# Routed expert tiles: one expert number held in a TensorE register in place of two loaded offsets

## The chip, the cores and the metric

The kernel runs on one core of a Trainium2 chip. The metric is the time of one execution on the device in microseconds (us); the number compared is the median of several runs.

## The reference

The program computes one block of a small vision tower. A state-space kernel makes 16 sequences of 256 tokens with 512 features each; a class token is put in front of each, so 257 tokens per sequence. Attention with a residual follows, and then a mixture of experts with a residual. The change is in the last part, of which this is the core:

```python
g = flat @ shared_gate.T
u = flat @ shared_up.T
shared_out = sigmoid(g) * u @ shared_down.T
weights = softmax(flat @ router_w.T)
top_w, top_idx = top_k(weights, 2)
comb = zeros_like(weights).at[rows, top_idx].add(top_w)
ge = einsum('nh,eih->nei', xb, wg)        # bf16, 8 experts, hidden 352
ue = einsum('nh,eih->nei', xb, wu)
de = einsum('nei,ehi->neh', sigmoid(ge) * ue, wd)
routed = (comb[:, :, None] * de).sum(axis=1)
return x + shared_out + routed
```

Each token counts only for its two chosen experts, so the kernel sorts tokens by expert and multiplies only what is needed.

## The kernel before

The phases run one after the other: the state-space kernel, attention, and the experts phase (`phase_experts`). The experts phase has three stages. In the first, per sequence, tokens are normalised and routed, their rows are written in bf16 to memory in a region per expert, and the shared expert is computed for two thirds of the sequences. At its end `list_tiles` on the vector engine (DVE) lists the tiles: a tile is 128 rows of one expert, and there are 72 of them (`ROUTED_TILES`). For each it writes a row of the integer table `tile_table`: where its rows are, and two offsets into the weights, expert x 352 (`HIDDEN`) and expert x 1536 (`HC * FEATURES`). The second stage is the routed one, in which the change lies. The third gathers the results and computes the shared expert for the sequences left.

In the routed stage every engine walks through the 72 tiles in an order written out by hand, and only semaphores connect them. SyncE (SP) reads a tile's rows, four tiles ahead (`read`, L1335 to L1338). TensorE's loop runs over `step`, and each step does four pieces of work, for four different tiles:

- tile `step`: four transposes of the rows into `expert_rows_bank` (L1562); DVE copies them to `expert_rows_t` (L1831);
- tile `step - 1`: eight matmuls of gate and up into `gate_up_routed` (L1573), four for each; ScalarE (ACT) takes the sigmoid (L1659), DVE multiplies (L1845);
- tile `step - 2`: three transposes of the hidden layer (L1583); DVE copies them (L1838, L1840);
- tile `step - 3`: three down matmuls into `expert_out_bank` (L1593); ACT copies the result (L1666), and GpSimd (POOL) sends it to memory (L1438).

Of the kernel before, what the change touches and what calls it, by code (L numbers as in the profile page):

```python
# [19 lines left out]
ALU = mybir.AluOpType  # L20
# [5 lines left out]
FEATURES = 512  # L26
# [6 lines left out]
EXPERTS, HIDDEN, TOPK = 8, 352, 2  # L33
HID_CHUNKS = [(0, 128), (128, 128), (256, 96)]
HC = len(HID_CHUNKS)
# [11 lines left out]
ROUTED_TILES = (TOPK * SEQS * KEYS + EXPERTS * (P - 1)) // P  # L47
# [1114 lines left out]
def phase_experts(nc, outer, arrays, out, resid, c, wt, scratch, shared_in):  # L1162
# [35 lines left out]
    with ExitStack() as ctx:  # L1198
        def sb(name, shape, dt=F32):
            return ctx.enter_context(nc.sbuf_tensor(name, shape, dt))  # L1200

        def sem(name):
            return outer.enter_context(nc.semaphore(name))
# [10 lines left out]
        table = sb("tile_table", [ROUTED_TILES, 4], mybir.dt.int32)  # L1214
# [83 lines left out]
        table_done = sem("table_done")  # L1298
# [24 lines left out]
        with nc.Block() as block:  # L1323
# [130 lines left out]
            def _(pe):  # L1454
# [91 lines left out]
                    if here:  # L1546
                        project_down(t)

                pe.wait_ge(table_done, 3)
                pe.wait_ge(returned_done, 1)  # L1550
                pe.wait_ge(routing_ready, 6)
                pe.wait_ge(base_stored, QT * len(EARLY))
                pe.wait_ge(weights_in, 16 * (2 * KC + HC))
                flat = down[:].rearrange("p e c n -> p (e c n)")
                for step in range(ROUTED_TILES + 3):
                    i = step
                    if i < ROUTED_TILES:
                        pe.wait_ge(rows_read[i % ROWS_AHEAD], 16 * (i // ROWS_AHEAD + 1))
                        if i:
                            pe.wait_ge(rows_t_done, i)  # L1560
                        for k in range(KC):
                            ins = nc.tensor.transpose(rows_bank[:, k * P:(k + 1) * P],  # L1562
                                                      rows_in[:, i % ROWS_AHEAD, k * P:(k + 1) * P], ident_b[:])
                        ins.then_inc(rows_turned_b, 1)
                    i = step - 1
                    if 0 <= i < ROUTED_TILES:
                        first = pe.value_load(table[i:i + 1, 1:2], min_val=0, max_val=(EXPERTS - 1) * HIDDEN)  # L1567
                        pe.wait_ge(rows_t_done, i + 1)
                        if i >= 2:
                            pe.wait_ge(hid_done_b, i - 1)  # L1570
                        for x, w in enumerate((gate, up)):
                            for k in range(KC):
                                ins = nc.tensor.matmul(gu_b[:, i % 2, x, 0:HIDDEN], rows_t[:, i % 2, k, :],  # L1573
                                                       w[:, k, bass.ds(first, HIDDEN)], start=(k == 0),
                                                       stop=(k == KC - 1))
                        ins.then_inc(gu_done_b, 1)
                    i = step - 2
                    if 0 <= i < ROUTED_TILES:
                        pe.wait_ge(hid_done_b, i + 1)
                        if i:  # L1580
                            pe.wait_ge(hid_t_done, i)  # L1581
                        for n, (begin, count) in enumerate(HID_CHUNKS):
                            ins = nc.tensor.transpose(hid_bank[0:count, n * P:(n + 1) * P],  # L1583
                                                      hid_b[:, i % 2, begin:begin + count], ident_b[:])
                        ins.then_inc(hid_turned, 1)
                    i = step - 3
                    if 0 <= i < ROUTED_TILES:
                        start = pe.value_load(table[i:i + 1, 2:3], min_val=0, max_val=(EXPERTS - 1) * HC * FEATURES)  # L1588
                        pe.wait_ge(hid_t_done, i + 1)
                        if i >= 2:  # L1590
                            pe.wait_ge(out_done, i - 1)  # L1591
                        for n, (begin, count) in enumerate(HID_CHUNKS):
                            ins = nc.tensor.matmul(down_bank[:, i % 2, :], hid_t[0:count, i % 2, n, :],  # L1593
                                                   flat[0:count, bass.ds(start + n * FEATURES, FEATURES)],
                                                   start=(n == 0), stop=(n == HC - 1))
                        ins.then_inc(down_done, 1)
# [81 lines left out]
            def _(dve):  # L1678
# [79 lines left out]
                def list_tiles():  # L1758
                    steps = [0]

                    def link(ins):

                        steps[0] += 1
                        ins.then_inc(table_chain, 1)
                        dve.wait_ge(table_chain, steps[0])

                    tiles, last, jump = (by_expert[:, k] for k in range(3))
                    expert, start, offset, held = (of_tile[:, k:k + 1] for k in range(4))
                    listed = slice(0, ROUTED_TILES)
                    dve.wait_ge(counted, 1)  # L1770
                    link(nc.vector.tensor_scalar(tiles, rt[:, 0:EXPERTS], 1.0 / P, (P - 1) / P - 0.5 + 0.5 / P,
                                                 ALU.mult, ALU.add))
                    link(nc.vector.tensor_scalar(tiles, tiles, ROUND, -ROUND, ALU.add, ALU.add))
                    link(nc.vector.tensor_tensor(ahead[:], c["earlier"][:],
                                                 tiles.unsqueeze(1).to_broadcast([P, EXPERTS, EXPERTS]), ALU.mult))
                    link(nc.vector.tensor_reduce(last, ahead[:], AX.X, ALU.add))
                    link(nc.vector.tensor_tensor(last, last, tiles, ALU.add))
                    link(nc.vector.tensor_scalar(reached[:, 0], last, number[:, 0:1], None, ALU.is_le))
                    link(nc.vector.tensor_tensor(reached[:, 1], reached[:, 0], tiles, ALU.mult))
                    link(nc.vector.tensor_reduce(of_tile[:, 0:2], reached[:], AX.X, ALU.add))  # L1780
                    link(nc.vector.tensor_tensor(start, number[:], start, ALU.subtract))
                    link(nc.vector.tensor_scalar(offset, expert, float(REGION), None, ALU.mult))
                    link(nc.vector.scalar_tensor_tensor(offset, start, float(P), offset, ALU.mult, ALU.add))
                    nc.vector.tensor_copy(table[:, 0:1], offset[listed]).then_inc(table_done, 1)
                    link(nc.vector.tensor_scalar(held, expert, EXPERTS - 1.0, None, ALU.min))
                    nc.vector.tensor_scalar(table[:, 1:2], held[listed], float(HIDDEN), None, ALU.mult).then_inc(table_done, 1)
                    nc.vector.tensor_scalar(table[:, 2:3], held[listed], float(HC * FEATURES), None,
                                            ALU.mult).then_inc(table_done, 1)

                    link(nc.vector.tensor_scalar(jump, tiles, float(P), -float(REGION), ALU.mult, ALU.add))  # L1790
                    crossing = [P, QT * TILES * PICKS, EXPERTS - 1]
                    places_of = place_of[:].rearrange("p s k -> p (s k)")
                    link(nc.vector.tensor_tensor(crossed[:], places_of.unsqueeze(2).to_broadcast(crossing),
                                                 region[:, 1:].unsqueeze(1).to_broadcast(crossing), ALU.is_ge))
                    link(nc.vector.tensor_tensor(crossed[:], crossed[:],
                                                 jump[:, 0:EXPERTS - 1].unsqueeze(1).to_broadcast(crossing), ALU.mult))
                    link(nc.vector.tensor_reduce(moved[:], crossed[:], AX.X, ALU.add))
                    nc.vector.tensor_tensor(returned[:].rearrange("p s k -> p (s k)"), moved[:], places_of,
                                            ALU.add).then_inc(returned_done, 1)
# [6 lines left out]
                for t in range(-1, TILES - 1):  # L1806
# [14 lines left out]
                    if coming:  # L1821
                        ln.dve_inv(dve, t + 2, width(t + 2))
                list_tiles()

                for step in range(ROUTED_TILES + 2):
                    i = step
# [6 lines left out]
                    i = step - 2  # L1833
# [8 lines left out]
                    i = step - 1  # L1842
# [144 lines left out]
```

## Time and profile before

| | us |
|---|---|
| median of 3 runs | 1699.62 (1698.29 to 1700.69) |
| profiled execution | 1700.79 |
| its span, first to last instruction | 1698.8 |
| routed stage in it, from the first row transpose to the last result's copy | 1348.5 to 1582.7 |
| late stage, to the end | 1582.7 to 1698.8 |

### The profile page before, as it was taken

The numbers are of one execution on the slowest core, as the hardware profiler recorded it, in microseconds if no ns is written. First come the engines' busy times: TensorE is split into PE (matmuls) and PEld (weight loads), VectorE is DVE, ScalarE is ACT, GpSimd is POOL, SyncE is SP. The second block draws the span as 40 slices with busy tenths as digits, with TensorE's granted clock in tenths as the row PEclk, the third lists the DMA queues.
The fourth block names the chain that finished last, engine by engine and source line by source line (L and its number), as shares of the span: only waits on it lengthen the run. The fifth ranks groups of instructions, "written<-read, shape, count | busy, mean of one in ns | idle before, by whom it ended". The sixth has DMA issues, their size and how long they took to land. (4 is left out here: it accounts for less than half of the span.)

```text
span 1698.8 us, 28627 instructions
## 1 busy us (share of the span) xinstructions
PE 1461.7 (86%) x9829; PEld 1157.4 (68%) x9829; DVE 836.9 (49%) x2081; ACT 678.9 (40%) x1506; POOL 544.3 (32%) x524
## 2 busy tenths in 40 slices
PE   0888878999999999999999857698889888887898
PEld 0878866788888888778788645476667555554565
DVE  7999244444444444445444423345544434333354
ACT  4565245444444445555454312333433233333100
POOL 2877321111111111101110026467666311111564
PEclk9999778999999999999999978799899899999998
DMA  7000697000000000000000007411011222222363
GB/s 207 1 1 1 216 386 274 0 0 0 0 0 0 0 0 0 0 0 0 0 0 1 1 18 155 99 38 44 32 38 38 89 86 84 82 83 74 115 204 124
DMA packets 71692, 105.76 MB, mean 62 GB/s; under 512 B 7824, under 2 KB 56144, under 8 KB 71360
## 3 DMA queue, kind: packets, MB, share of 16 engines
q1 hardware_dynamic: 57872, 69.80, 12.4%
q0 software_dynamic: 13744, 34.94, 7.5%
q8 instruction: 48, 0.79, 0.2%
q14 instruction: 28, 0.23, 0.0%
HBM read 48.79 MB, written 64.59 MB: 67 GB/s over the span
## 5 line engine op out<-in xcount | busy, mean ns | idle before, releaser
L933 ACT ACTIVATE prob<-scores,neg_max 128x257 f32<-128x257 f32 x256 | 119.0, 470 | 231.0 <-DVE neg_max L1016 230.5
L789 PE MATMUL bank<-qkv_input_hi,qk_weights_hi 128*128 128x256 f32 x512 | 160.0, 313 | 2.3 <-DVE qkv_input_lo L1069 1.5
L448 PE MATMUL s4d_acc<-mix,prod_re 128*128 128x128 f32 (+1 forms) x512 | 101.6, 281 | 62.8 <-DVE mix L412 41.8
L789 PE MATMUL bank<-qkv_input_hi,qk_weights_lo 128*128 128x256 f32 x512 | 144.8, 283 | 0.0
L789 PE MATMUL bank<-qkv_input_lo,qk_weights_hi 128*128 128x256 f32 x512 | 144.8, 283 | 0.0
L485 POOL TENSOR_TENSOR ln_pair<-ln_square 128x512 f32<-128x512 f32 (+2 forms) x34 | 42.0, 1237 | 320.2 <-ACT ln_square L507 320.0
L548 POOL TENSOR_TENSOR ln_out<-ln_centred,ln_inv 128x1024 f32<-128x1024 f32 (+1 forms) x17 | 37.8, 2224 | 296.5 <-PE bank L808 266.3
L827 PE MATMUL bank<-feats,attn_w_vo 128*128 128x256 f32 x512 | 123.9, 385 | 4.9 <-ACT values L962 3.7
L448 PEld LDWEIGHTS s4d_acc<-mix,prod_re 128*128 128x128 f32 x512 | 78.7, 194 | 66.5 <-issue 41.7
L789 PEld LDWEIGHTS bank<-qkv_input_hi,qk_weights_hi 128*128 128x128 f32 x512 | 97.3, 190 | 32.5 <-issue 31.7
L1016 DVE TENSOR_REDUCE neg_max<-scores 128x2 f32<-128x514 f32 x128 | 88.5, 692 | 49.8 <-PE scores L707 48.7
L827 PEld LDWEIGHTS bank<-feats,attn_w_vo 128*128 128x128 f32 x512 | 94.7, 190 | 20.6 <-ACT values L962 6.7
L1438 POOL DMA_DIRECT2D expert_out_by_tile<-expert_out x72 | 39.0, 542 | 204.2 <-ACT expert_out L1666 200.1
L450 PE MATMUL s4d_acc<-mix,prod_im 128*128 128x128 f32 (+1 forms) x512 | 100.0, 277 | 0.0
L789 PEld LDWEIGHTS bank<-qkv_input_lo,qk_weights_hi 128*128 128x128 f32 x512 | 97.8, 191 | 0.7
L789 PEld LDWEIGHTS bank<-qkv_input_hi,qk_weights_lo 128*128 128x128 f32 x512 | 97.7, 191 | 0.0
L707 PE MATMUL scores<-keys,queries 64*128 64x257 f32 x512 | 90.7, 431 | 5.2 <-POOL ln_out L548 5.2
L717 PE MATMUL turned<-ident,prob 128*128 128x128 f32 x512 | 78.4, 276 | 14.5 <-DVE prob_cls L1028 14.5
L205 POOL TENSOR_TENSOR mix_part<-coef,blk 128x512 f32<-128x512 f32 x64 | 77.4, 1238 | 26.5 <-DVE blk L395 26.5
L1026 DVE TENSOR_SCALAR prob<-prob,inv_denom 128x256 f32<-128x256 f32 x256 | 83.1, 367 | 4.5
L732 PE MATMUL weighed<-prob_t,values 128*64 128x128 f32 x1024 | 85.0, 285 | 0.0
L1064 DVE SCALAR_TENSOR_TENSOR resid<-bank,bias_out,resid 128x256 f32 (+1 forms) x64 | 31.0, 484 | 107.2 <-PE bank L829 107.2
(278 smaller groups left out, 3592.5 us busy)
## 6 DMA issues: line engine op xcount, KB each, us to landing
expert_rows_by_region<-zeros SPq DMA_DIRECT2D x34, 1024.0 KB, 10.7
expert_rows<-expert_rows_by_region SPq DMA_DIRECT2D x72, 128.0 KB, 2.0
expert_out_by_tile<-expert_out POOLq DMA_DIRECT2D x72, 128.0 KB, 2.0
out<-store SPq DMA_DIRECT2D x32, 256.0 KB, 2.6
coef<-in_x SPq DMA_DIRECT2D x4, 1024.0 KB, 15.4
gate<-in_gate POOLq DMA_DIRECT2D x4, 704.0 KB, 11.0
up<-in_up POOLq DMA_DIRECT2D x4, 704.0 KB, 22.6
kept_normed<-normed_ring SPq DMA_DIRECT2D x5, 512.0 KB, 2.6
```

The lines of the kernel that those rows point to most:

```text
L205: nc.gpsimd.tensor_tensor(mix_part[:, part, half_of(half)], coef[:, part, hs, :].unsqueeze(2).to_broadcast([P, HALF, BLOCKS, SEQS]), blk[: ...
L448: nc.tensor.matmul(out, prod_re[:, half, k].rearrange("p a b -> p (a b)"), moving, start=True, stop=False)
L450: ins = nc.tensor.matmul(out, prod_im[:, half, k].rearrange("p a b -> p (a b)"), moving, start=False, stop=True)
L485: nc.gpsimd.tensor_tensor(self.pair[:, :, 0:w], src[:, 0:2], src[:, 2:4], ALU.add).then_inc(self.pair_done, 1)
L707: ins = nc.tensor.matmul(scores[:, u % 2, hh, 0:KEYS], queries[rows, pair, qt * P:(qt + 1) * P], kt[rows, pair, :], start=True, stop=True)
L717: ins = nc.tensor.transpose(turned[:, hh, k, :], prob[:, u % 2, hh, k * P:(k + 1) * P], c["ident"][:])
L732: ins = nc.tensor.matmul(fsum[rows, qt * P:(qt + 1) * P], v[:, k, head * HEAD_DIM:(head + 1) * HEAD_DIM], prob_t[:, u % 2, hh, k, :], star ...
L789: ins = nc.tensor.matmul(proj[:, query, :], ws[:, which, k, cols], xs[:, k, :], start=(k == 0 and n == 0), stop=(k == KC - 1 and n == 2))
L827: nc.tensor.matmul(proj[:, OUT_SLOT[oc], :], w[WO][:, k, cols], feats[:, k, :], start=(k == 0), stop=False)
L933: nc.scalar.activation(prob[:, u % 2, hh, :], scores[:, u % 2, hh, 0:KEYS], ACT.Exp, bias=neg_max[:, u, hh:hh + 1], accum_out=denom[:, u, ...
L1016: nc.vector.tensor_reduce(neg_max[:, u, :], scores[:, u % 2, :, 0:KEYS], AX.X, ALU.max, negate=True).then_inc(max_done, 1)
L1026: nc.vector.tensor_scalar(prob[:, u % 2, hh, 0:CHANNELS], prob[:, u % 2, hh, 0:CHANNELS], inv_denom[:, u, hh:hh + 1], None, ALU.mult).then ...
```

## The change

TensorE no longer loads two offsets per tile. It loads the expert's number once, keeps it in a register through the steps in which the tile is worked on, and multiplies it there. The load of tile i + 1 stands behind the gate and up matmuls of tile i; that of tile 0 stands ahead of the loop. The table keeps the expert's number in place of the two products.

```diff
-                pe.wait_ge(table_done, 3)
+                pe.wait_ge(table_done, 2)
...
                 flat = down[:].rearrange("p e c n -> p (e c n)")
+                held = {}
+
+                def load_expert(i):
+                    held[i] = pe.value_load(table[i:i + 1, 1:2], min_val=0, max_val=EXPERTS - 1)
+
+                load_expert(0)
                 for step in range(ROUTED_TILES + 3):
...
                     i = step - 1
                     if 0 <= i < ROUTED_TILES:
-                        first = pe.value_load(table[i:i + 1, 1:2], min_val=0, max_val=(EXPERTS - 1) * HIDDEN)
+                        first = held[i] * HIDDEN
                         pe.wait_ge(rows_t_done, i + 1)
...
                         ins.then_inc(gu_done_b, 1)
+                        if i + 1 < ROUTED_TILES:
+                            load_expert(i + 1)
...
                     i = step - 3
                     if 0 <= i < ROUTED_TILES:
-                        start = pe.value_load(table[i:i + 1, 2:3], min_val=0, max_val=(EXPERTS - 1) * HC * FEATURES)
+                        start = held.pop(i) * (HC * FEATURES)
                         pe.wait_ge(hid_t_done, i + 1)
...
                     link(nc.vector.tensor_scalar(held, expert, EXPERTS - 1.0, None, ALU.min))
-                    nc.vector.tensor_scalar(table[:, 1:2], held[listed], float(HIDDEN), None, ALU.mult).then_inc(table_done, 1)
-                    nc.vector.tensor_scalar(table[:, 2:3], held[listed], float(HC * FEATURES), None,
-                                            ALU.mult).then_inc(table_done, 1)
+                    nc.vector.tensor_copy(table[:, 1:2], held[listed]).then_inc(table_done, 1)
```

## Rows read from the trace of the kernel before

**Rows 1.** The page: the chain that ended last, by line, share of the span

```profile
PE gate_up_routed L1573 6%; PE expert_out_bank L1593 3%; PE gate_up_late L1491 2%; PE total_late L1499 2%; PE expert_rows_bank L1562 1%; PE hid_routed_bank L1583 1%; PE total_late L1502 1%; POOL routed_rows L1447 1%; DMA routed_rows<-expert_out_by_tile,returned 0%; PE total L1499 0%; DVE store L1868 0%; DVE store L1871 0%; DVE hid_routed_t L1838 0%; DVE hid_shared L1853 0%; PE total L1502 0%
```

**Rows 2.** Timeline of TensorE: start, length, line, operation, count, [idle before, its cause]

```profile
1498.35 0.39 PE L1562 MATMUL expert_rows_bank<-ident_bf,expert_rows 128*128 128x128 bf16 x4
1498.93 0.77 PE L1573 MATMUL gate_up_routed<-gate,expert_rows_t 128*128 x4 [0.20 <-issue]
1499.54 0.76 PE L1573 MATMUL gate_up_routed<-up,expert_rows_t 128*128 x4
1500.13 0.33 PE L1583 MATMUL hid_routed_bank<-ident_bf,hid_routed 128*128 128x128 bf16 x3
1500.82 0.82 PE L1593 MATMUL expert_out_bank<-down,hid_routed_t 128*128 x3 [0.35 <-issue]
...
1502.07 0.77 PE L1573 MATMUL gate_up_routed<-gate,expert_rows_t 128*128 x4 [0.20 <-issue]
```

**Rows 3.** Waits from 1354.6 to 1572.8: who, for what, total us, times, longest

```profile
PE expert_out_bank L1593 <- issue: 21.1, 60, 0.4
PE gate_up_routed L1573 <- issue: 17.5, 68, 0.5
```

**Rows 4.** Both loads' lines, whole run: ns min/median/max, first and last start us

```profile
L1567 PEldq TENSOR_LOAD <-tile_table x72: 297/306/484, 1349.6 to 1575.8; - x72
L1567 PEldq FUSED_REGOPS  x72: 151/151/165, 1350.1 to 1576.2; - x72
L1567 PEldq SEQ_ASSERT  x72: 18/18/32, 1350.3 to 1576.4; - x72
...
L1588 PEldq TENSOR_LOAD <-tile_table x72: 297/307/672, 1356.4 to 1580.4; - x72
```

**Rows 5.** One tile of TensorE's sequencer, 1501.1 to 1504.4, line by line

```profile
L1560 PEldq EVENT_SEMAPHORE  x2: 51/51/51, 1501.1 to 1504.3; - x2
...
L1567 PEldq TENSOR_LOAD <-tile_table x1: 305/305/305, 1501.2 to 1501.2; - x1
...
L1570 PEldq EVENT_SEMAPHORE  x1: 51/51/51, 1501.9 to 1501.9; - x1
...
L1573 PEldq FUSED_REGOPS  x4: 42/46/46, 1502.0 to 1502.4; - x4
...
L1573 PEldq ALU_OP  x4: 32/32/32, 1502.5 to 1502.8; - x4
...
L1588 PEldq TENSOR_LOAD <-tile_table x1: 307/307/307, 1503.2 to 1503.2; - x1
...
L1591 PEldq EVENT_SEMAPHORE  x1: 51/51/51, 1503.9 to 1503.9; - x1
```

**Rows 6.** Start of the stage: busy us and counts, clock, DMA; sequencer and TensorE rows

```profile
1349.70:1353.10 3.40, 2.92 (x15) 1.60 (x13) 0.42 (x1) 0.04 (x1) 0.00 (x0) 0.50 0.85 278
...
L1567 PEldq TENSOR_LOAD <-tile_table x1: 308/308/308, 1351.5 to 1351.5; - x1
...
L1573 PEldq ALU_OP  x7: 32/32/32, 1351.0 to 1353.0; - x7
...
1353.17 0.76 PE L1573 MATMUL gate_up_routed<-gate,expert_rows_t 128*128 x4
```

**Rows 7.** Busy PE, PEld, DVE, ACT, POOL, clock, DMA share, GB/s; table; SyncE's waits; reads

```profile
1354.58:1500.00 145.42, 117.81 (x825) 74.69 (x823) 58.45 (x184) 47.62 (x91) 24.42 (x45) 1.00 0.27 85
...
L1787 DVE TENSOR_SCALAR tile_table<-tile_columns x1: 140/140/140, 1341.0 to 1341.0; 72x1 int32<-72x1 f32 x1
...
SPq L1338 <- PE expert_rows_bank L1562: 136.9, 65, 2.6
...
expert_rows<-expert_rows_by_region SPq DMA_DIRECT2D x65, 128.0 KB, 2.0
```

**Rows 8.** The chain in order of time, at the stage's end: start us, us, what

```profile
1582.13 0.59 ACT expert_out L1666
...
1583.01 1.97 DMA expert_out_by_tile<-expert_out
```

## The prediction, made before the change was run

> **What bounds the kernel now.** I first read the page's chain of work that ended last: the edited stage is on it, since its gate and up matmuls (L1573) and its down matmuls (L1593) are the two largest lines [rows 1]. The stage makes 72 tiles one after the other, so the question is what sets the time of one tile. Look at the timeline of TensorE over one tile [rows 2]. The gate matmuls of two tiles in a row begin at 1498.93 and 1502.07, 3.14 us apart, and TensorE stands still twice in between: 0.20 us ahead of the gate matmuls and 0.35 us ahead of the down matmuls, both put down to "issue", that is to no other engine. The view of waits says the same of the whole stretch: 17.5 us and 21.1 us of "issue", and little else [rows 3].
>
> "Issue" is TensorE's own sequencer, so I read its instructions next. Both edited places hold a value_load, and each is three instructions: a TENSOR_LOAD of 0.306 us, a FUSED_REGOPS of 0.151 us (the check of the bounds) and a SEQ_ASSERT of 0.018 us, 72 times in each place [rows 4]. One tile of the sequencer, line by line [rows 5]: wait for the row transposes at 1501.1, load 1501.2, wait for gate/up 1501.9, its eight matmuls' register work from about 1502.0 to 1502.8, second load 1503.2, wait for the down matmuls 1503.9, next tile 1504.3. It never stops for long at a wait; it simply takes 3.2 us to get through its list. Over the stage the first loads of 72 tiles start at 1349.6 to 1575.8 [rows 4], 226.2/71 = 3.19 us per tile.
>
> TensorE itself needs less. Ends of matmuls are modelled in the trace, so I go from start to start [rows 2]: eight gate and up matmuls hold it from 1498.93 to 1500.13, 1.20 us; three down matmuls from 1500.82 to 1501.48, 0.66. Four transposes last 0.39 and three 0.33, so one more is worth 0.06: 0.24 and 0.18. The sum is 2.28 us. So the stage is bound by the sequencer at 3.19 us, with TensorE's own 2.28 us a floor beneath it.
>
> **The change part by part.** *The second load goes.* From the start of a load to the sequencer's next instruction it is 1501.2 to 1501.9, and 1503.2 to 1503.9 [rows 5]. The three instructions alone are 0.306 + 0.151 + 0.018 = 0.475 us [rows 4]; the steps between them are seen only in tenths, and 0.7 is rounded up as likely as down. I take 0.65 us, with 0.475 and 0.75 as its bounds. All of it lies on the path, since the sequencer is what the stage waits for: 72 x 0.65 = 46.8 us.
>
> [...]
>
> *The first load moves.* It is now issued behind the gate and up matmuls of the tile ahead, not in front of its own. This hides nothing by itself as long as the sequencer is the bound: its list still holds one load of 0.65 us. New list per tile: 3.19 - 0.65 = 2.54 us, still above TensorE's 2.28. What changes is which matmuls wait: with no load between the row transposes and gate/up, the sequencer is ahead of TensorE when it reaches the new load, and the idle time is all ahead of the hidden transposes, about 2.54 - 2.28 = 0.26 us per tile, instead of 0.55 in two places. For this the sequencer has to be able to run ahead, past matmuls that have not begun. [...]
>
> *The products.* Expert times 352 and expert times 1536 are now formed by the sequencer. Before, every gate and down matmul has one FUSED_REGOPS ahead of it and every up matmul one ALU_OP of 0.032 us [rows 5]. The trace does not show how the multiplication will be expressed. Lower bound: it joins the FUSED_REGOPS that is there, whose 42 and 46 ns in [rows 5] suggest some 4 ns for one operation more; 7 x 4 = 28 ns per tile, 2.0 us in all. Upper bound: an instruction of its own at each of the eleven addresses. Such an instruction costs 0.032 us and a step to the next of about (0.65 - 0.475)/3 = 0.06, together 0.09 us; 11 x 0.09 = 0.99 us per tile. [...]
>
> *What surrounds it.* The load of tile 0 now stands ahead of the first transpose; it is the same load as before, moved. The vector engine makes two columns of the table and not three, one operation less of 0.14 us [rows 7] at 1341.0. It is worth nothing: the stage's first transpose comes only at 1348.5, behind waits for results made later. Without that cover it would be 0.14 us once. The SyncE queue keeps its own load and its reads. It is released by the transposes and waited 136.9 us in the stretch, over 2 us per tile; a read lands 2.0 us after issue and is issued four tiles ahead [rows 7]. The other engines are busy 40%, 33% and 17% (58.45, 47.62 and 24.42 of 145.42 us), so at 2.54 us per tile they come to about 50%, 41% and 21% [rows 7]. The waits behind which a new stall could stand are on work one whole tile old. After the last tile the chain goes through one copy (0.59) and one transfer (1.97) to the gathers as before [rows 8]; the late stage starts earlier and keeps its length.
>
> Sum: 46.8 - 2.0 = 44.8 us off. The profiled execution took 1700.79 us, 1.17 above the median of 1699.62; 1700.79 - 44.8 = 1656.0, and on the median 1654.8. I say 1655.
>
> **The rivals.** (a) *The products get an instruction each per section*, two per tile: 0.18 x 72 = 13.0 us given back, gain 33.8, time 1665.8. For it: the trace shows no such product. Against it: the packed FUSED_REGOPS. (b) *The load behind gate/up is not overlapped.* If it starts only when TensorE has begun its last up matmul, each tile costs TensorE's 2.28 plus the load's 0.65 plus 0.1 to issue the next, 3.03 us: gain (3.19 - 3.03) x 72 = 12 us, 1688. Against it stand [rows 6]. (c) *Something else becomes the bound between 2.54 and 3.19*, most likely the transfers, which carry 128 KB in and out per tile: at 85 GB/s now, 107 then, while 278 GB/s were reached at the start of the stage [rows 6, 7]. A gain of 20 to 40, 1660 to 1680. (d) *More is gained.* The tile in [rows 2] took 3.14 and the mean is 3.19; the extra 0.05 is in odd pauses of the sequencer. If they went with the instructions, 72 x 0.05 = 3.6 more; with the block at its upper bound of 0.75, 7 more: 1648 to 1651. (e) *Slower.* The products are formed anew, each as an instruction of its own, at every one of eleven addresses, on the sequencer: 0.99 - 0.65 = 0.34 us more per tile, 24.5 us, 1724. It decides from 0.65/0.09 = 7.2 such instructions per tile; seven would leave no change (1698.2).
>
> **How the numbers follow.** Forecast 0.74; (a) 0.10; (b) 0.05; (c) 0.04; (d) 0.03; (e) 0.04, of which 0.01 for no change. A measurement of this kernel can tell 0.2%, 3.4 us, from no change. Faster by more: 0.96; within: 0.01; slower: 0.03. The forecast's own bounds are the block (0.60 to 0.70 by the tenths, +-3.6 us) and the products (0 to 4). For 8 in 10 I take 1650 to 1667, which holds the forecast, (a) and part of (c) and (d).
>
> **What would show it.** TENSOR_LOAD x72 on TensorE's sequencer in place of 144; the start-to-start time of a tile 2.5 to 2.6 us; no "issue" ahead of the gate matmuls and the down matmuls beyond 0.1; idle time of about 0.3 ahead of the hidden transposes (L1583 before), put down to "issue"; FUSED_REGOPS of 46 to 55 ns and no more register instructions per matmul than now; the granted clock in the stage 1.00 as now [rows 7]. Wrong it would be if the tile takes 2.8 or more with new register instructions in the list (a, e), if the new load starts only after the last up matmul (b), or if the waits name a DMA or another engine ahead of the transposes (c).

## The result and the profile after

The changed kernel takes 1651.01 us in the median of 4 runs (1649.84 to 1653.17), the kernel before 1698.95 (1697.16 to 1700.69, 4 runs). The ratio is 0.9716, with a 95% interval of 0.970 to 0.9732: 48 us faster. The forecast was 1655, in a range of 1650 to 1667: the result lies 1 us inside its lower end. The profiled execution took 1650.26 us, its span 1648.3.

In the changed kernel the load is at L1558, gate and up at L1579, the hidden transposes at L1591, the down matmuls at L1601. First the timeline of TensorE over one tile, which answers to [rows 2].

```profile
1448.91 0.76 PE L1579 MATMUL gate_up_routed<-gate,expert_rows_t 128*128 x4
1449.51 0.76 PE L1579 MATMUL gate_up_routed<-up,expert_rows_t 128*128 x4
1450.29 0.33 PE L1591 MATMUL hid_routed_bank<-ident_bf,hid_routed 128*128 128x128 bf16 x3
1450.51 0.82 PE L1601 MATMUL expert_out_bank<-down,hid_routed_t 128*128 x3
1451.17 0.39 PE L1568 MATMUL expert_rows_bank<-ident_bf,expert_rows 128*128 128x128 bf16 x4
1451.40 0.76 PE L1579 MATMUL gate_up_routed<-gate,expert_rows_t 128*128 x4
```

Gate follows gate after 2.49 us, where it was 3.14. Both pauses of before are gone: the down matmuls hold TensorE for 0.66 us and the transposes follow, gate/up begin 0.23 us after the transposes did. The pause now stands behind the up matmuls, where the sequencer works on the load: up begins at 1449.51 and its four matmuls are worth 0.60, but the hidden transposes begin at 1450.29, 0.18 later than they could, and the down matmuls some 0.05 later than they could: 0.22 us behind the start of the transposes, where e5 shows 0.17.

The view of waits, 1351 to 1526, says it for the whole stage (who, for what, total us, times, longest). It answers to [rows 3]:

```profile
PEld hid_routed_bank L1591 <- issue: 26.2, 69, 0.6
```

The 26.2 us are 0.38 per tile, seen by the weight loads, which begin ahead of their matmuls (at 1450.26 ahead of 1450.29 in this tile); the "issue" ahead of gate/up has left the list, and of that ahead of the down matmuls 0.8 us remain, in four waits.

The sequencer, whole run (ns min/median/max, first and last start), beside [rows 4]. The last row is the wait in front of gate/up, which every tile but the first two has.

```profile
L1558 PEldq TENSOR_LOAD <-tile_table x72: 297/304/487, 1347.3 to 1525.5; - x72
...
L1579 PEldq FUSED_REGOPS  x288: 46/46/51, 1349.1 to 1527.3; - x144
...
L1601 PEldq FUSED_REGOPS  x216: 46/46/46, 1354.5 to 1530.8; - x108
...
L1576 PEldq EVENT_SEMAPHORE  x70: 51/51/51, 1352.7 to 1526.8; - x70
```

The same two kinds of row of the kernel before:

```profile
L1593 PEldq FUSED_REGOPS  x216: 42/46/46, 1357.1 to 1581.4; - x108
...
L1570 PEldq EVENT_SEMAPHORE  x70: 51/51/51, 1355.2 to 1576.5; - x70
```

Two things are to be seen. There are 72 loads in place of 144, and no more register instructions ahead of the matmuls than before: 288 and 216 FUSED_REGOPS, of which the one of 42 ns in each group [rows 5] now takes 46. And the last rows give the time of a tile better than a single pair: 70 starts are 69 tiles, (1576.5 - 1355.2)/69 = 3.207 us before and (1526.8 - 1352.7)/69 = 2.523 us after. The difference, 0.684 us, times 72 is 49 us; the medians differ by 48, so this is the whole gain. I use this number for all kernels below.

The window that answers to [rows 7] (PE, PEld, DVE, ACT, POOL busy, clock, DMA share, GB/s):

```profile
1354.58:1500.00 145.42, 139.99 (x1021) 86.67 (x1042) 73.61 (x232) 60.66 (x116) 30.91 (x57) 1.00 0.33 107
```

TensorE's clock was granted at 1.00, as before; DVE is at 51%, ACT at 42%, POOL at 21%, the transfers at 107 GB/s. The end of the stage is as in [rows 8], one copy and one transfer of 1.97 us, and the copy begins 51.4 us earlier:

```profile
1530.73 0.59 ACT expert_out L1674
```

### The profile page after: what moved, and what is told of

It is laid out like the page before. It is cut to its first block and busy times, and to the rows that moved or that the text cites. A ratio compares the mean times of both kernels' runs of the same rounds, so it can differ in the third digit from the quotient of the medians.

```text
span 1648.3 us, 28385 instructions
## 1 busy us (share of the span) xinstructions
PE 1449.8 (88%) x9805; PEld 1147.5 (70%) x9829; DVE 836.7 (51%) x2080; ACT 679.6 (41%) x1506; POOL 545.0 (33%) x524
## 5 line engine op out<-in xcount | busy, mean ns | idle before, releaser
L1023 DVE RECIPROCAL inv_denom<-denom 128x2 f32<-128x2 f32 x128 | 21.0, 164 | 126.6 <-ACT prob L933 126.6
```

## The experiments

The question is whether the gain is the removed load (theory S: the stage takes as long as the list of TensorE's sequencer) or the new place of the one that stayed, and what the products cost. Each edit is told against the changed kernel or against the one before, and each time against runs of the kernel before on the same chip.

### The place of the load: e1, e2, e8

e1 puts the one load back in front of its own matmuls:

```diff
-                load_expert(0)
...
+                        load_expert(i)
                         first = held[i] * HIDDEN
...
-                        if i + 1 < ROUTED_TILES:
-                            load_expert(i + 1)
```

> The changed kernel, but its one load per tile stands again in front of the tile's own gate and up matmuls; the sequencer's list is as long, only the load's place differs. Theory S (the stage's time is the length of the sequencer's list, the place of a load is free): 2.52 us per tile as in the changed kernel, 1651 us, within 2 us of it, with the idle time moved back ahead of gate/up. Rival P (part of the gain came from hiding the load behind matmuls): the 0.20 us of idle ahead of gate/up come back, 0.20 x 72 = 14 us, 1665 us.

Measured: 1658.12 us, ratio 0.9745 (0.9727 to 0.9764), 2.614 us per tile ((1536.6 - 1356.2)/69). So 42.5 of the 48 us come without the new place. The rest depends on it, which S did not say: 5.4 us by these gains (47.9 - 42.5), 0.091 x 72 = 6.6 us by the time of a tile, 7 us by the two medians, which are of different chips. The intervals of the two ratios just touch (0.970 to 0.9732 and 0.9727 to 0.9764); the tiles tell them apart more clearly. The amount of P (1665) is not met either. Half of the answer is in the rows of e1:

```profile
L1558 PEldq TENSOR_LOAD <-tile_table x72: 299/379/566, 1351.7 to 1535.8; - x72
```

The load itself is longer there: 0.379 us in the median and 0.398 on the mean of 64 of them, against 0.304 and 0.308 in the changed kernel. 0.09 x 72 = 6.5 us, which is all that e1 lacks. The view of waits of e1 also puts 10.9 us ahead of gate/up down to DVE's `hid_routed` (L1849). That is not it: in the timeline this operation ends at 1450.11, and the gate matmuls, which begin only at 1450.37, still had the sequencer's work ahead of them. Why the load is longer is taken up below.

e2 is the kernel before with both loads moved and nothing else:

```diff
+                held = {}
+                def load_offsets(i):
+                    held[i] = (pe.value_load(table[i:i + 1, 1:2], min_val=0, max_val=(EXPERTS - 1) * HIDDEN),
+                               pe.value_load(table[i:i + 1, 2:3], min_val=0, max_val=(EXPERTS - 1) * HC * FEATURES))
+                load_offsets(0)
...
-                        first = pe.value_load(...)
+                        first = held[i][0]
...
                         ins.then_inc(gu_done_b, 1)
+                        if i + 1 < ROUTED_TILES:
+                            load_offsets(i + 1)
...
-                        start = pe.value_load(...)
+                        start = held.pop(i)[1]
```

> The kernel before, both loaded offsets kept, but both loads of a tile moved behind the gate and up matmuls of the tile ahead; no products. Theory S: no change from before, 3.21 us per tile, 1699 us, within 3. Rival P (the place hides a load): the idle 0.20 and 0.35 us per tile go in part, 1660 to 1685 us.

Measured: 1695.73 us, ratio 0.9976 (0.996 to 0.9992), 3.154 us per tile. A move alone is worth some 4 us of the 48. P's 14 to 39 us are excluded. The gain is clear of no change, but its interval (1.4 to 6.8 us) holds S's 3, so S is not refuted by it. In the trace the irregular pauses between the sequencer's instructions are fewer: what they take beyond the usual step is 0.12 us per tile before, 0.09 in the changed kernel and 0.04 in e2. What they are stays open.

e8 moves the changed kernel's load one piece of work on:

```diff
-                        if i + 1 < ROUTED_TILES:
-                            load_expert(i + 1)
...
                         ins.then_inc(hid_turned, 1)
+                    if 0 < step < ROUTED_TILES:
+                        load_expert(step)
```

> The changed kernel with its load behind the hidden transposes (L1591) instead of behind the gate and up matmuls; the list is as long. Theory S with the amendment of e1 (a TENSOR_LOAD takes longer only where it meets a transfer in flight; there 0.40 instead of 0.31 us): 2.52 to 2.55 us per tile, 1651 to 1654 us, the idle time ahead of the down matmuls. Rival P (a load is cheap only behind the long matmuls, dear behind short ones): 1657 us or more with a TENSOR_LOAD of 0.31 us as it is.

Measured: 1654.87 us (1651.18 to 1657.64), ratio 0.9727 (0.9697 to 0.9757). The tile takes 2.529 us, the load 0.304 in the median, and the idle time is now ahead of the down matmuls, 17.9 us of "issue" seen by the weight loads. In the stage e8 is the changed kernel. Its median is 4 us higher, 1 us above what S allows, with an interval that contains the changed kernel's ratio; it would also contain P's 1657, so it is the time of the tile that speaks against P.

### The products: e3 and e6

e3 is the changed kernel with the number loaded twice, at the two old places, so that against before only the products are added:

```diff
+                        load_expert(i)
                         first = held[i] * HIDDEN
...
+                        load_expert(i)
                         start = held.pop(i) * (HC * FEATURES)
```

> The changed kernel with the products, but the expert number is loaded twice per tile, at the two old places; so against before only the products are added. Theory S with packed products: 2 x 0.004 us per tile on the list, 0.6 us in all, 1699 to 1701 us. Rival A (the products cost instructions of their own, hidden in the changed kernel's sum): 0.18 us per tile, 1712 us.

Measured: 1699.57 us, ratio 1.0 (0.9984 to 1.0015), 3.210 us per tile against 3.207. The products cost nothing that can be told from noise (2.6 us either way), and rival (a) of the prediction, 13 us, falls. With it the gain is settled: what e3 lacks of the changed kernel is the one load less, 3.210 - 2.523 = 0.687 us per tile.

e6 gives rival (e) what it asked for, more instructions on the list. The load gets no bounds, and the program then checks them where each address is formed:

```diff
-                    held[i] = pe.value_load(table[i:i + 1, 1:2], min_val=0, max_val=EXPERTS - 1)
+                    held[i] = pe.value_load(table[i:i + 1, 1:2])
```

```profile
L1579 PEldq SEQ_ASSERT  x576: 18/18/28, 1349.2 to 1634.0; - x192
L1579 PEldq FUSED_REGOPS  x360: 37/51/186, 1349.0 to 1633.3; - x180
...
L1601 PEldq FUSED_REGOPS  x432: 37/108/173, 1356.1 to 1638.7; - x144
```

There are 360 and 432 FUSED_REGOPS where 288 and 216 were, four more per tile (11 per tile, with the check at the load 8 before), and at each of the two lines the long ones take 0.173 us (two of them up to 0.186), nearly four times the 0.046 of one that only forms an address. With the step of 0.058 us that follows each of the long ones, four of them are 0.93 us, and the eleven SEQ_ASSERT per tile (x576 at L1579, x216 at L1601) are 0.85 us; less the check of 0.29 us at the load that went, the list grows by 1.49 of the 1.52 us measured. What was expected too low was the price of such a FUSED_REGOPS (0.11) and their number (three). A check is thus dear by itself and not for a wait on the load: here it stands far from any load.

### The price of a load: e5, e7, e4

e5 leaves out the check and nothing else; e7 does the same to both loads of the kernel before.

```diff
-                    held[i] = pe.value_load(table[i:i + 1, 1:2], min_val=0, max_val=EXPERTS - 1)
+                    held[i] = pe.value_load(table[i:i + 1, 1:2]).with_bounds(min_val=0, max_val=EXPERTS - 1)
```

> The changed kernel, the load's check of its bounds left out (FUSED_REGOPS 0.151, SEQ_ASSERT 0.018 and two steps between instructions of about 0.06, 0.29 us per tile); the output is the same. Theory S: the list falls from 2.52 to 2.23 us, below TensorE's own 2.28, so TensorE becomes the bound at 2.28 to 2.32 us per tile: 14 to 17 us faster than the changed kernel, 1634 to 1637 us. Rival C (a transfer or another engine already bounds the changed kernel): no change from it, 1649 to 1652 us.

Measured: 1631.33 us, ratio 0.9591 (0.9573 to 0.961), 2.233 us per tile ((1509.5 - 1355.4)/69), 0.290 less than the changed kernel. At the load's line one row is left, TENSOR_LOAD x72 with 0.305 us in the median: the FUSED_REGOPS of 0.151 and the SEQ_ASSERT of 0.018 there were the check. That is 20 us more gained, and it is the fastest kernel of the study with the reference's output. It is 3 us less than the 1634 expected, as TensorE's own time is not the 2.28 us that I had taken. Nothing but instructions of the sequencer went, so the "issue" ahead of the hidden transposes was its work; in the waits of the stage 26.2 us have become

```profile
PEld hid_routed_bank L1591 <- issue: 0.4, 2, 0.3
```

> The kernel before with both loads in their places, without their checks of the bounds (0.209 + 0.077 = 0.286 us each on the list). Theory S: 3.21 - 0.57 = 2.64 us per tile, 41 us faster than before, 1658 us. If the load's latency were what counts and the check were hidden in it, no change: 1699 us.

Measured: 1659.43 us, ratio 0.9765 (0.9737 to 0.9793), 2.636 us per tile: 3.207 - 2.636 = 0.571, so 0.286 for each check, as S expected. The load proper with its step is the rest of the block, 0.65 - 0.29 = 0.36 us.

e4 has no load on TensorE at all, and constant addresses; tile i takes expert i modulo 8, so its output is not the reference's:

```diff
-                    held[i] = pe.value_load(table[i:i + 1, 1:2], min_val=0, max_val=EXPERTS - 1)
+                    held[i] = i % EXPERTS
```

> The changed kernel without any register load or register work in TensorE's routed loop: tile i takes expert i modulo 8 instead of the table's, so the routed part of the output is another. It gives TensorE's own time. In the run without the check TensorE already shows no idle time at 2.23 us per tile. Theory S: the floor is that same 2.23, so no gain over that run, 1629 to 1632 us. Rival F (the list of the sequencer still costs something there): down to 2.1 us per tile, 1620 us.

Measured: 1628.62 us (1626.77 to 1630.25), ratio 0.9582 (0.9555 to 0.9608). In e4 the lines of gate and up (L1579) and of down (L1601) have no register instruction, where the changed kernel has 288 FUSED_REGOPS and 288 ALU_OP, and 216 FUSED_REGOPS. In both windows, of e4 and then of e5, TensorE is never idle by the profile's measure:

```profile
1354.58:1500.00 145.42, 145.42 (x1174) 95.44 (x1173) 82.77 (x260) 68.13 (x130) 35.31 (x66) 1.00 0.36 118
```

```profile
1354.58:1500.00 145.42, 145.42 (x1172) 96.05 (x1170) 83.41 (x262) 67.68 (x129) 34.34 (x64) 1.00 0.39 127
```

In e4's timeline gate follows gate after 2.24 us (1449.46 and 1451.70). TensorE's own floor is thus the 2.23 us of e5, and what can be gained with these matmuls in this stage ends near 1629 us. The list of e5 comes to the same, 2.523 - 0.29 = 2.23, so e5 alone could not tell which of the two bounds it; e4, which has no such list, can. The transfers carry 127 GB/s without being the bound, which ends rival (c).

### Why the load is longer in front of gate/up: e10, e11, e9

During one load of e1 of 0.381 us, in the window 1449.43 to 1449.83, the DMA view has one queue at work:

```profile
q0 software_dynamic: 31, 0.10, 73.0%
```

This is the transfer of the results. POOL had issued it, as the timeline of POOL in e1 shows (start, length, engine; in brackets the idle time before and who ended it):

```profile
1448.23 0.54 POOL L1438 DMA_DIRECT2D expert_out_by_tile<-expert_out  x1 [2.12 <-ACT expert_out L1672]
```

The issue begins 1.20 us ahead of the load.

e10 is e1 with that sending later, e11 is e1 with the reading of rows later, the other transfer of the stage:

```diff
                     pool.wait_ge(out_done, i + 1)
+                    pool.wait_ge(gu_done_b, min(i + 4, ROUTED_TILES))       # e10
...
                         sp.wait_ge(rows_turned_b, i - ROWS_AHEAD + 1)
+                        sp.wait_ge(gu_done_b, i - ROWS_AHEAD)               # e11
```

> The kernel with its one load in front of gate/up (2.61 us per tile, TENSOR_LOAD 0.398 us on the mean), and POOL sends a tile's result only after the next gate and up matmuls, about 1.2 us later than before. Theory R (the load is slowed by the transfer of the results, whose packets begin while the load runs): TENSOR_LOAD back to 0.31 us, 2.52 us per tile, 1651 us. Rival W (the place in front of gate/up costs by itself, or the read of the rows does it): 0.40 us and 1658 us as before.

> The kernel with its one load in front of gate/up, and SyncE issues the read of a tile's rows only after the next gate and up matmuls, about 1.2 us later. Theory R (the results' transfer slows the load, not the read): TENSOR_LOAD stays near 0.40 us, 2.6 us per tile, 1658 us. Rival W2 (the read slows it): 0.31 us, 1651 us.

Measured: e10 1649.16 us, ratio 0.9711 (0.9695 to 0.9728), 2.528 us per tile; e11 1654.35 us (2 runs), ratio 0.9743 (0.9723 to 0.9764), 2.599 us per tile. The loads, e10 and then e11:

```profile
L1559 PEldq TENSOR_LOAD <-tile_table x72: 297/304/488, 1352.0 to 1530.2; - x72
```

```profile
L1559 PEldq TENSOR_LOAD <-tile_table x72: 297/378/517, 1348.6 to 1531.6; - x72
```

With the results sent later the load is back at 0.304 us and what e1 lacked is gone, although it still stands in front of gate/up. With the rows read later it stays at 0.378. Theory R holds in this: the place matters through POOL's sending of the results. In e10 the same sending meets another load instead, that of SyncE, which took 0.274 us in the median in e1; it costs no time there, since SyncE waits for TensorE anyway (82.8 us in all from 1352 to 1530):

```profile
L1335 SPq TENSOR_LOAD <-tile_table x72: 267/447/509, 1345.7 to 1516.6; - x72
```

The read of the rows is harmless: in the kernel before, packets of it were in flight during the second load in 65 of 72 tiles, and that load took 0.307 in the median [rows 4].

e9 puts the load at the head of the step, ahead of the row transposes.

```diff
                 for step in range(ROUTED_TILES + 3):
+                    if 0 < step < ROUTED_TILES:
+                        load_expert(step)
```

> The changed kernel with its load at the head of the step, ahead of the row transposes, some 0.1 us earlier against the results' transfer than in front of gate/up. Theory R: TENSOR_LOAD between 0.31 and 0.40 us, so 2.52 to 2.61 us per tile, 1651 to 1658 us, by how much of the transfer it still meets. If its place alone counted (behind the long down matmuls, so well hidden), it would be the changed kernel's 1651 with 0.31 us.

Measured: 1660.78 us (2 runs), ratio 0.9781 (0.9762 to 0.9801), 2.655 us per tile, and the load is the longest of all:

```profile
L1558 PEldq TENSOR_LOAD <-tile_table x72: 297/456/707, 1350.4 to 1536.1; - x72
```

The direction is R's, the amount is outside what I expected of it (0.31 to 0.40). It stands 1.07 us behind the issue of the results in the median, where e1's stands 1.17.

R as I put it, that a load is longer where it meets the transfer, says too much, and e7 shows it. Its first load starts 1.30 us behind the issue in the median and has packets of the results' transfer beside it in 67 of 72 tiles; here is the row of this load, and the queue at work during one of 0.302 us (1467.72 to 1468.02, issued by POOL at 1466.42):

```profile
L1567 PEldq TENSOR_LOAD <-tile_table x72: 297/307/524, 1351.3 to 1536.6; - x72
```

```profile
q0 software_dynamic: 25, 0.05, 47.8%
```

It is not lengthened. What decides is when the load starts. Over all runs, a load of TensorE that started 1.00 to 1.05 us behind POOL's issue took 0.510 us in the median (21 loads), at 1.10 to 1.15 us 0.418 (41), at 1.20 to 1.25 us 0.322 (45), at 1.25 to 1.30 us 0.307 (22): those that started at 0.95 to 1.25 us ended at about the same moment, 1.51 to 1.55 us behind the issue, as if held until then. SyncE's loads in e10 fit, with 0.447 us at 1.05. The first packets of the results' transfer start 1.11 to 1.12 us behind the issue in the median of each run but e9, where it is 1.25. What holds the load, those first packets or another part of the sending, no run shows.

## Why the prediction was right, point by point

*What bounds the stage.* Right. The list of the sequencer bounds it, at 3.207 us per tile (predicted from 3.19), and TensorE's own time is a floor. I gave 2.28 for the floor; e5 shows 2.23. The 0.06 us that I took for one more transpose is rounded up: in e5 four of them hold TensorE for 0.22 to 0.23 us and three for 0.17, in place of 0.24 and 0.18. The profile's busy time would not have shown this floor: in the window of the changed kernel it is 139.99 of 145.42 us, 96%, while 2.23 of 2.523 us are 88%. It gives each gate matmul 0.313 us, and the four of them, 0.76 us long by it, are followed by the up matmuls 0.60 us after their start.

*The second load goes.* The block was sized right: e5 and e7 show 0.286 to 0.290 us for the check, and a TENSOR_LOAD of 0.304 to 0.307 with one step is 0.36, together 0.65. The gain per tile came out larger, 0.684 against 0.65 - 0.028 = 0.622, for the reason under "Products" and because there are fewer pauses; e3 against the changed kernel has 0.687 for the load alone. 0.03 us per tile of it are pauses (0.12 before, 0.09 after), which I counted only in case (d), and their cause is open.

*The first load moves.* "This hides nothing by itself" was right for the list, since e1, e8 and e10 have the same list and, but for the length of the load itself, the same time, and the idle time went where I said, ahead of the hidden transposes, 2.523 - 2.23 = 0.29 us per tile (0.26 predicted). The step that missed is that the place is free. It decides at what moment of POOL's sending the load starts: 6.6 us between e1 and the changed kernel, by their tiles. The change put it into a quiet spot, 2.32 us behind the issue in the median where e1's stands 1.17, and my sum, which took the load at the length it had before, was right for that spot by luck and would have been too favourable for e1. That the sequencer can run ahead, the trace of before shows: at a granted clock of 0.50 the last register instruction of tile 1's eight matmuls started at 1353.0, and the first of the eight began at 1353.17 [rows 6]. The transposes of tile 2 began at 1352.82, so at 1353.0 two of them were under way, and ten matmuls, the other two transposes and the eight, were issued or being issued and not begun.

*The products.* I took them at the lower of my two bounds, 28 ns per tile, 2.0 us in all. That no product needs an instruction of its own was my estimate, and no row of before shows it; e3 does, with 288 and 216 FUSED_REGOPS and 288 ALU_OP of 0.032 us, as many as before. Measured: one FUSED_REGOPS in each of the two places went from 42 to 46 ns and the others stayed, 8 ns per tile, 0.6 us. Why the others did not grow, the trace does not show. This term was 1.4 us too large and is part of the 4 us by which 1655 was too high; the pauses, 0.03 x 72 = 2 us, are most of the rest.

*What surrounds it.* Right: the late stage kept its length to 0.9 us (1582.7 to 1698.8 before, 1531.3 to 1648.3 after), and no other engine entered. The half clock at the start of the stage [rows 6] did not come in the changed kernel's profile: 1349.70 to 1353.10 has 0.50 before and 1.00 after. It explains none of the 0.684 us per tile, which are counted from 1355.2 on, behind it; and in e3's profile it did not come either (1.00 in the same window), whose time is that of before.

*The rivals.* (a) and (c) are excluded by e3 and e5. (b) is excluded by the changed kernel's trace, where the load of the tile in the timeline above starts at 1449.5, when the first up matmul began (1449.51) and not the last. (d), a little more gained than forecast, is what happened in part: its pauses, at two thirds of their price. (e) did not happen, and e6 shows that the mechanism it named is real and costs what the list says.

## What to carry to other kernels

Where a matrix engine waits for "issue", read its sequencer's rows and add up the list: a loaded offset was 0.65 us each, of which 0.29 was the check of its bounds, and the product with a number that is already in a register was 4 ns in each place. Remove loads and checks first and move them last; when you move one, look at what else is being sent when it starts (0.304 against 0.456 us here). Once the list is shorter than the matmuls (2.23 us here), stop: the next gain must come from the matmuls.

## What the runs showed of the hardware that was not expected

A TENSOR_LOAD of the sequencer took 0.304 us, but 0.378 to 0.456 in the median (up to 0.707, at 1.01 us behind) where it started some 1.1 to 1.2 us behind POOL's sending of results; at 1.30 us behind, with the packets of the same transfer beside it, it took 0.307 again. The read of rows by SyncE, as large (128 KB), left it at 0.307. A FUSED_REGOPS of a check took 0.151 us behind a load and 0.173 far from any, one that forms an address 0.037 to 0.051. In the changed kernel, e4 and e5 the stage ran from 1354.58 to 1500.00 with 107 to 127 GB/s of transfers beside it and TensorE's clock at 1.00.
